# Routing of the second expert layer's first two groups moved into the Mamba steps, and the decay sums as one 512-column matmul

## What was changed

Call 3 (20 tiles) is normalised, turned and given its logits one quad of four tiles at a time in Mamba steps 8 to 12; its routing chain runs on VectorE in steps 13 to 15, and its 40 scatters are issued by GpSimd in steps 15 to 17. Its scratch takes the place of the down-projection weights W2, which are loaded again. Call 4 (28 tiles) is normalised and given its logits in step 15, and its chain runs in steps 16 to 18. Its 56 scatters follow the last Mamba step. The third group's riders go with pairs 4 to 11 instead of 1 to 8. The hardware loop over steps 7 to 14 is written out on all engines. The decay sums go from four 128-column matmuls with the masked steps as weights to one 512-column matmul with the constant triangle as weights. The diff is cut.

```diff
+        XN3 = at("m", [SIZE[3], P])
+        W2F = W2[:, :, :, :].rearrange("p e h c -> p (e h c)")
+        n3 = NE * SIZE[3]
+        R3 = [W2F[:, i * n3:(i + 1) * n3].rearrange("p (a b) -> p a b", b=NE) for i in range(8)]
+        jb3 = W2F[:, 8 * n3:8 * n3 + 2 * PAIRS[3] * NE].rearrange("p (a b) -> p a b", b=NE)
+        CC3 = W2F[:, 2048:2048 + 2 * n3]
+        xnT3 = W2F[:, 2560:2560 + 4 * P]
...
+        RIDE_AT = (1, 4)
+        ROUTE_AT = 8
+        SCATTERED_IN = {QUADS - 1: (0, 9), QUADS: (9, 13), QUADS + 1: (13, SIZE[3])}
+        def xn_tile(c, t):
+            return XN3[:, t, :] if c == 3 else XN[:, t if c == 4 else BEGIN[c] + t, :]
+        def lists(c):
+            return R3 if c == 3 else R
...
                         if f == 1:
-                            sp.wait_ge(m_fx, QUADS)
+                            sp.wait_ge(tiles_known, c + 1)
+                            sp.dma_start(W2[:, :, :, :], w2p).then_inc(s_w1, DMAS)
+                            sp.wait_ge(m_s, QT * QUADS)
                         sp.wait_ge(scattered[c], DMAS * 2 * SIZE[c])
                         for u in range(TR):
                             slots_load(c, u, u)
...
+            def scatter(c, t0, t1):
                 g = c % GROUPS
-                pool.wait_ge(placed, c + 1)
-                if g == 2:
-                    pool.wait_ge(rider_xn, RIDE0[c // GROUPS + 1])
-                else:
-                    pool.wait_ge(xn_ready, QUAD0[c + 1])
-                if c < GROUPS:
-                    pool.wait_ge(s_zero[c], DMAS)
-                for t in range(SIZE[c]):
+                if t0 == 0:
+                    pool.wait_ge(placed, c + 1)
+                    if g == 2:
+                        pool.wait_ge(rider_xn, RIDE0[c // GROUPS + 1])
+                    else:
+                        pool.wait_ge(xn_ready, QUAD0[c + 1])
+                    if c < GROUPS:
+                        pool.wait_ge(s_zero[c], DMAS)
+                for t in range(t0, t1):
                     for w in range(2):
                         pool.indirect_dma_start(
                             out=xs[c], out_offset=bass.IndirectOffsetOnAxis(ap=pos[g][:, w, t:t + 1], axis=0),
-                            in_=XN[:, BEGIN[c] + t, :], in_offset=None).then_inc(scattered[c], DMAS)
+                            in_=xn_tile(c, t), in_offset=None).then_inc(scattered[c], DMAS)
...
-                pool.tensor_tensor(SLH[i % 2], rep(LOW, HEADS), bc(DA[u][:, 4 * i:4 * i + 4], P), ALU.mult
+                pool.tensor_tensor(SLH[i % 2], rep(TRI, HEADS), bc(DA[u][:, 4 * i:4 * i + 4], P), ALU.mult
...
+                if k >= QUADS - 1:
+                    scatter(3, *SCATTERED_IN[k])
...
-                scatter(c)
-                scatter(c + 1)
+                if f == 0:
+                    scatter(c, 0, SIZE[c])
+                scatter(c + 1, 0, SIZE[c + 1])
                 gather_first(c)
-                scatter(c + 2)
+                scatter(c + 2, 0, SIZE[c + 2])
...
-                    for k in range(-1, LATE + 1):
-                        step(k, k % 2, True, k >= 0, k >= 1, k >= 2)
-                    with pool.Fori(0, (QUADS - 2 - LATE) // 2) as b:
-                        own.enter(b, POOL_PER)
-                        for u in (1, 0):
-                            step(2 * b + LATE + (2 - u), u, True, True, True, True)
-                        own.leave((QUADS - 2 - LATE) // 2)
-                    step(QUADS - 1, 1, False, True, True, True)
-                    step(QUADS, 0, False, False, True, True)
-                    step(QUADS + 1, 1, False, False, True, True)
+                    for k in range(-1, QUADS + 2):
+                        step(k, k % 2, k < QUADS - 1, 0 <= k < QUADS, k >= 1, k >= 2)
...
+                if c == 3:
+                    act.wait_ge(logits_done, q)
+                    act.activation(xnT3, psA[:, :], ACT.Copy).then_inc(xnt_ready, 1)
+                else:
+                    wait(act, logits_done, q - 1)
+                    act.activation(xnT[q % 2], (psR if c == 4 else psTr[q % 2])[:, :], ACT.Copy).then_inc(xnt_ready, 1)
...
+                if late:
+                    normalise(4, 0)
                 if now:
                     xt_(k, 1)
+                if late:
+                    copy_xn(4, 0)
+                    normalise(4, 1)
...
+                if early:
+                    normalise(3, m)
...
+                bank = psTr[q % 2]
+                if c == 3:
+                    pe.wait_ge(m_sz, QT * (ROUTE_AT + m + 1) + 3)
+                    bank = psA
+                if c == 4:
+                    pe.wait_ge(m_ex, QT * QUADS - 1)
+                    pe.wait_ge(xnt_ready, q)
+                    bank = psR
...
+                rows, at_, bank = xnT[q % 2], GTILES * m * NE, psL
+                if c == 3:
+                    rows, at_, bank = xnT3, 288, psS
+                    pe.wait_ge(m_s, QT * (ROUTE_AT + m) + 3)
+                if c == 4:
+                    at_, bank = 288 + GTILES * m * NE, psS
+                    pe.wait_ge(m_s, QT * (QUADS - 1) + (1, 1, 2, 3, 3, 3, 3)[m])
...
+            def counts(c):
+                n = NE * SIZE[c]
+                pe.wait_ge(chosen, c + 1)
+                oh = lists(c)[4][:, 0:SIZE[c], :].rearrange("p a b -> p (a b)")
+                bank, at_ = psC, 256
+                if c == 3:
+                    pe.wait_ge(m_sz, QT * QUADS - 1)
+                    bank, at_ = psA, n
+                if c == 4:
+                    pe.wait_ge(m_s, QT * QUADS)
+                    bank, at_ = psS, n
+                pe.matmul(bank[:, 0:n], UP, oh, start=True, stop=True)
+                pe.matmul(bank[:, at_:at_ + n], ONE, oh, start=True, stop=True).then_inc(counted, 1)
...
-                for h in range(HEADS):
-                    last = pe.matmul(R[:, h * P:(h + 1) * P], SLH[i % 2][:, h, :], TRI, start=True, stop=True)
-                last.then_inc(m_r, 1)
+                pe.matmul(R[:, :], LOW, SLH[i % 2].rearrange("p h l -> p (h l)"), start=True, stop=True).then_inc(m_r, 1)
...
+                    if 0 <= k + 2 - ROUTE_AT < SIZE[3] // GTILES:
+                        pe.wait_ge(xnt_ready, QUAD0[3] + k + 3 - ROUTE_AT)
...
+                if early:
+                    turn_xn(3, m)
+                if k == ROUTE_AT + 6:
+                    counts(3)
...
-                for g in range(2):
-                    route(GROUPS * f + g)
-                if f == 0:
-                    fold()
-                    pe.wait_ge(s_w1, DMAS * 3)
+                pe.wait_ge(s_w1, DMAS * (3 + f))
...
+            def keep_logits(c, m0, m1):
+                dve.wait_ge(logits_done, QUAD0[c] + m1)
+                n = NE * GTILES * (m1 - m0)
+                link(dve.tensor_tensor(lists(c)[0][:, GTILES * m0:GTILES * m1, :],
+                                       psS[:, 288:288 + n].rearrange("p (a b) -> p a b", b=NE),
+                                       rep(sm("bg"), GTILES * (m1 - m0)), ALU.add))
...
+                first, second, third = (k == ROUTE_AT + 5 + i for i in range(3))
+                drain, drained = k == QUADS, k == QUADS + 1
...
+                if first:
+                    chain(3, 0)
+                if drain:
+                    chain(4, 0)
...
+                if drain:
+                    chain(4, 1)
+                    chain(4, 2)
+                if drained:
+                    chain(4, 5)
+                    dve.wait_ge(counted, 5)
+                    chain(4, 6)
+                    chain(4, 7)
+                if k == QUADS + 2:
+                    chain(4, 11)
+                    chain(4, 12)
+                    chain(4, 13)
...
+                if k == ROUTE_AT - 1:
+                    layer_norm(0, SIZE[3], 1)
+                if k == QUADS - 2:
+                    layer_norm(BEGIN[4], SIZE[4], 1)
...
-                else:
-                    route(3)
-                    route(4)
...
-                    layer_norm(0, BEGIN[5], 2)
```

More of the change, by code:

```diff
@@ L54 @@
 MAGIC = float(0x5F3759DF)
-POOL_PER, DVE_PER = 62, 53
 LN_EPS, RMS_EPS = 1e-5, 1e-6
@@ L205, in macaron @@
         CV = at("m", [NX, QT * P])
-        XC = [at("m", [4, QT * P]) for _ in range(2)]
-        U = at("m", [QT, P])
         UN = at("m", [QT, P])
         UT = [at("m", [3 + QT * P]) for _ in range(2)]
+        XC = [at("m", [4, QT * P]) for _ in range(2)]
         SZ = [at("m", [QT, 256]) for _ in range(2)]
@@ L323, in since @@
                 return None
-            return j + (PAIRS[c - 1] if c % GROUPS == 1 else 0) - (SIZE[GROUPS * f + 2] // 2 + 1)
+            return j + (PAIRS[c - 1] if c % GROUPS == 1 else 0) - (SIZE[GROUPS * f + 2] // 2 + RIDE_AT[f])
         EXP_AT, GAP_AT, COUNT_AT = 3, 10, 10
-        LONG = tuple(-(-(SIZE[GROUPS * f + 2] // 2 + 20 - PAIRS[GROUPS * f]) // TR) for f in range(2))
+        LONG = tuple(-(-(SIZE[GROUPS * f + 2] // 2 + RIDE_AT[f] + 19 - PAIRS[GROUPS * f]) // TR) for f in range(2))
```

(160 more changed lines are left out.)

71 lines of the change are left out of this document (55 added, 16 removed).

## The computation

```python
def _L0_ffn_ref(x, W1, b1, W2, b2, Wg, bg):       # 8 experts, 512 hidden, top 2
    gate_scores = jax.nn.softmax(jnp.einsum('btc,ce->bte', x, Wg) + bg, axis=-1)
    h = jax.nn.relu(jnp.einsum('btc,ech->bteh', x, W1) + b1)
    expert_out = jnp.einsum('bteh,ehc->btec', h, W2) + b2
    topk_scores, topk_idx = jax.lax.top_k(gate_scores, TOP_K)
    top_probs = jax.nn.softmax(topk_scores, axis=-1)
    sel = jnp.take_along_axis(expert_out, topk_idx[..., None], axis=2)
    return jnp.sum(sel * top_probs[..., None], axis=2)
...
x = x + 0.5 * _L0_ffn_ref(_layernorm(x), ...)
x = x + _L0_attn_ref(_layernorm(x), ...)   # rmsnorm, mamba2 (scan with L = exp(segsum(A))), then a gated MLP
x = x + 0.5 * _L0_ffn_ref(_layernorm(x), ...)
```

## The kernel as it stood

| | |
|---|---|
| median of 3 runs | 1551.94 us (1550.75 to 1552.97) |
| the profiled execution's own time, and its span | 1551.4 us, 1549.5 us |
| busy: PE, weight loads, DVE, ACT, POOL | 1292.7, 1126.5, 1005.1, 824.5, 770.2 us |
| mean granted TensorE clock | 0.933 |

### Its profile

One profiled execution on the slowest core, in us unless ns is written; L12 is line 12 of the kernel. 1 busy time (PEld: TensorE's weight loads), 2 busy tenths in 40 slices (PEclk: granted clock), 3 DMA queues, 4 the chain that ended last, 5 costly groups with the idle time before them and its releaser, 6 DMA issues. The chain is left out here.

```text
span 1549.5 us, 34173 instructions
## 1 busy us (share of the span) xinstructions
PE 1292.7 (83%) x9115; PEld 1126.5 (73%) x9116; DVE 1005.1 (65%) x3131; ACT 824.5 (53%) x2094; POOL 770.2 (50%) x1169
## 2 busy tenths in 40 slices
PE   4489999999567889997999999997760999999960
PEld 4379999999355676775767777775450999999960
DVE  6734554777487688888888888886353455447552
ACT  4346666665444555664656566662440566666630
POOL 0776376174635643443444444441137751771766
PEclk9999999999778899999999999999955999999985
DMA  9533343243000000000000000000002332442452
GB/s 348 235 102 113 92 120 118 79 122 93 24 8 14 14 15 1 1 1 1 1 2 0 1 0 1 0 0 1 0 23 65 104 107 79 124 120 83 122 163 76
DMA packets 119155, 99.80 MB, mean 64 GB/s; under 512 B 13552, under 2 KB 107760, under 8 KB 118640
## 3 DMA queue, kind: packets, MB, share of 16 engines
q1 hardware_dynamic: 102640, 64.72, 13.8%
q0 software_dynamic: 16384, 33.59, 7.6%
HBM read 47.40 MB, written 50.86 MB: 63 GB/s over the span
## 5 line engine op out<-in xcount | busy, mean ns | idle before, releaser
L428 POOL DMA_INDIRECT arena<-ys,pos x256 | 245.0, 957 | 231.0 <-DMA ys<-arena 149.5
L416 POOL DMA_INDIRECT xs<-arena,pos x256 | 246.5, 963 | 158.2 <-issue 77.4
L923 PE MATMUL bank<-arena 128*128 128x128 f32 x2432 | 299.8, 277 | 2.3 <-ACT arena L616 2.3
L948 PE MATMUL bank<-W,arena 128*128 x2432 | 296.6, 275 | 1.0 <-DVE arena L1435 1.0
L1435 DVE TENSOR_SCALAR arena<-bank,arena 128x128 f32<-128x128 f32 x608 | 171.2, 344 | 188.5 <-PE bank L923 145.7
L923 PEld LDWEIGHTS bank<-arena 128*128 128x128 f32 x2432 | 286.6, 194 | 3.8 <-ACT arena L616 3.8
L948 PEld LDWEIGHTS bank<-W,arena 128*128 128x128 f32 x2432 | 283.5, 192 | 1.3 <-issue 1.3
L625 ACT ACTIVATE arena<-W 128x516 f32 x304 | 177.2, 641 | 64.0 <-ACT arena L631 43.7
L631 ACT ACTIVATE arena<-bank,arena 128x128 f32<-128x128 f32 x608 | 172.5, 374 | 2.5 <-PE bank L923 2.5
L616 ACT ACTIVATE arena<-bank 128x256 f32<-128x256 f32 (+1 forms) x152 | 62.0, 408 | 195.8 <-PE bank L907 163.0
L1454 DVE TENSOR_TENSOR arena<-bank,B 128x128 f32<-128x128 f32 x304 | 73.9, 284 | 68.9 <-PE bank L948 66.6
(11 more groups left out here) (216 smaller groups left out, 2413.0 us busy)
## 6 DMA issues: line engine op xcount, KB each, us to landing
arena<-xs SPq DMA_DIRECT2D x152, 128.0 KB
ys<-arena SPq DMA_DIRECT2D x152, 128.0 KB
xs<-arena SPq DMA_DIRECT2D x1, 4096.0 KB, 27.9
xs<-arena,pos POOLq DMA_INDIRECT x256, 2.2
arena<-ys,pos POOLq DMA_INDIRECT x256, 2.5
out<-X SPq DMA_DIRECT2D x8, 512.0 KB, 5.3
xs<-arena SPq DMA_DIRECT2D x1, 3072.0 KB, 35.8
xs<-arena SPq DMA_DIRECT2D x1, 2560.0 KB, 13.3
```

The lines of the kernel that those rows point to most:

```text
L416: pool.indirect_dma_start(out=xs[c], out_offset=bass.IndirectOffsetOnAxis(ap=pos[g][:, w, t:t + 1], axis=0), in_=XN[:, BEGIN[c] + t, :], i ...
L428: pool.indirect_dma_start(out=rows[:, w, :], out_offset=None, in_=ys[c], in_offset=bass.IndirectOffsetOnAxis(ap=pos[c % GROUPS][:, w, t:t ...
L923: last = pe.matmul(psHid[par][a][:, h * P:(h + 1) * P], w1c[2 * r + a][:, h * P:(h + 1) * P], xT[par][:, a * P:(a + 1) * P], start=True, s ...
L948: last = pe.matmul(psOut[par][:, a * P:(a + 1) * P], Hh[par][:, h, a * P:(a + 1) * P], W2[:, ds(e[a], 1), h, :], start=(h == 0), stop=(h = ...
```

## Forecast, written ahead of the run

The prediction saw one serial path between Mamba and the second expert layer, a gap of 82.4 us. Sum: 1552 - 75 + 20 - 5 = 1492, with the written-out loop 1488 us, range 1466 to 1512.

## On the chip

The edit saved 1.5% of the run time.

The changed kernel took 1529.17 us (median of 4 runs, 1526.09 to 1531.13) against 1551.35 us before: a ratio of 0.985, 95% interval 0.9837 to 0.9864. That is 22 us faster; 64 were forecast, and the time lies above the range.

A forecast was written before the change was run, and what follows sets the result against it.

The forecast's parts named there:

- The gap: Between last Mamba quad and first expert matmul: moving call 3's route and scatters out removes about 75 of 82.4 us.
- Call 4 in the last steps: Drain of Mamba: the 28-tile chain keeps VectorE busy about 15 us, the drain has idle time; counted as 10 us added.
- Call 3 in steps 7 to 15: Mamba steps 8 to 15: turns, logits and the chain of call 3 add 10 us.
- Decay and loop: Mamba: one decay matmul saves 7 us at most, counted as 5; writing the loop out may take 1492 to 1488.
- The strongest way to end slower: Steps 8 to 17: each added in-order wait stalls all engines, 8 us or more a step, giving some 1560 us; slower 0.04.

## Looking back

### Why the gain was a third of the forecast

The change moves the routing of two groups of tiles, call 3 (20 tiles) and call 4 (28 tiles), from the gap behind the Mamba block into the Mamba steps, which are counted here from one write of finished rows on VectorE to the next.

**The main cause: Mamba took back 62 us.** Measured against a kernel with the loop written out and the new decay alone, the time from the first to the last finished Mamba quad rose from 546.5 to 608.6 us. The forecast had 20 us there, 10 for each call. With call 4's routing put back behind Mamba it was 576.3 us, so call 3's routing cost 29.9 us and call 4's 32.3. The forecast started from the time that the chains keep VectorE busy, and read that for call 4 from a stretch that cuts off the chain's start: the chain takes 17.2 us of VectorE (from 1155.23 to 1175.51 us before the change), not 15. What it had no term for cost more: the layer norms in VectorE's queue in steps 7 and 14, behind which TensorE waits, and the clock that TensorE loses after such a wait.

**The gap: right.** The forecast said that about 75 us of the 82 between the last Mamba quad and the first expert matmul would go. Counted from the start of the quad's last write, 83.1 us became 6.3, 76.8 less. It laid all of this to call 3, but with call 4's routing still behind Mamba the gap was 37.6 us, so call 3 closed 45.5 and call 4 the other 31.3. The scatters do lie in idle time of GpSimd: moving 26 of the 40 out of steps 15 and 16 left those steps at 61.4 and 20.7 us and only made the gap 32.8 us longer.

**Call 4 in the last steps: wrong, and the reason for half of the miss.** The forecast counted 10 us for call 4 in the drain, the last Mamba steps, in which engines have idle time. Taken out again, call 4's routing gave back 32.3 us in Mamba and cost 31.3 us behind it, and the kernel took 1529.4 us, as with it (1529.2). So the second half of the change gained nothing. The chain that the forecast had priced was cheap: in steps 16 and 17 it gave VectorE 13.8 us more to do and lengthened them by 1.9 us. But step 14 grew from 38.0 to 50.7 us and step 15 from 44.0 to 61.5. In step 14 TensorE waits 4.8 us for VectorE, whose queue is held by the norm of 28 tiles for 5.7 us, then 2.4 us for the rows that ScalarE normalises, and is busy 5.5 us longer, with four matmuls more and the clock at 0.87 in place of 1.00. Each turn of call 4 puts such a wait for ScalarE at the head of TensorE's queue, with Mamba's own matmuls behind it; the seven of them were 10.6 us. With the turns reading rows that need no normalising, all work kept, the kernel took 1518.2 us (four executions, 1513.8 to 1525.1), 11.0 less. In the fastest of them, which was profiled, steps 14 and 15 fell by 15.1 us, 9.6 of it because the same 439 matmuls took 77.2 us instead of 86.8: the clock read 0.93 and 0.95 in these steps, and 0.87 and 0.85 with the wait. So a third to a half of the 32.3 us was these waits, together with the clock. The rest goes with what stays: the wait of 4.8 us behind the norm, which stands in both kernels, and the turns, copies and logits; it was not split further.

The Trainium skill, page "TensorE: Matmul & The Clock Gate", section "Part 1: The HAM clock gate", says that the array falls to 1.2 GHz when it has been idle and returns to 2.4 GHz once it is busy. The trace agrees: the clock was 0.50 from 1055 to 1065 us, after a wait of 4.8 us, and 32 matmuls that began there took 5.62 us against 3.84 at the full clock.

**Call 3 in steps 7 to 15: wrong in size.** The forecast had 10 us for turns, logits and chain; it was 29.9: 7.8 in step 7, 9.0 in steps 8 to 12, 5.2 in step 13, 6.1 in step 15, and 1.8 net in steps 14, 16 and 17. Step 7 holds only the norm of 20 tiles, which the forecast did not count. In the full steps TensorE is busy for 37.4 of 38.6 us and VectorE for 33.5, and a piece in one place of VectorE's queue is paid in full: computing the norms twice lengthened step 7 by 3.4 us for 3.3 us of added work. In the changed kernel step 7 grew by 8.0 us: TensorE waits 4.5 us for VectorE behind the norm, and its same 200 matmuls take 40.9 us at a clock of 0.93 instead of 37.4 at 1.00. The other steps were not taken apart. Call 3 still pays, because it closes more than it costs: 29.9 us in Mamba against a gap that fell from 83.1 to 37.6.

**Decay and loop: the sum near, the terms wrong.** The forecast gave 5 us to the decay as one matmul and "a little" (4 us) to the loop. The two together made Mamba 6.6 us shorter and the kernel 1547.4 us, ratio 0.9961. In steps written out in both kernels the decay gave some 0.15 us a step; its matmuls, of as many columns as before, were busy 71.4 us in that kernel in place of 75.6, and 74.0 in the changed one, whose clock is lower in places. The steps of the former loop fell by 8.4 us, and the last three grew by 2.4, at a clock of 0.91 instead of 0.95.

The sum with what was measured: -76.8 for the gap, +62.2 for both routings inside Mamba, -6.6 for decay and loop, and -1.8 for what lies ahead of the first finished quad (-2.85, within what it moves between runs) and behind the gap (+1.04, where the third group's riders now go with later pairs; it was not taken apart): -23.0, the difference of the spans. **The strongest way to end slower** that the forecast named was that each in-order wait stalls all engines, 8 us or more a step, and pays the gap back. That is the mechanism seen in steps 7, 14 and 15, which grew by 8 us or more in part through such waits and the clock; but steps 8 to 12 grew by 1.8 us each, and the whole did not undo the gain.

### What to carry to other kernels

Work moved from a gap into a pipelined loop is paid in the step that receives it. Price it there by its time in the queue of its own engine, as far as another engine waits behind it, plus every wait that it puts at the head of an in-order queue with other work behind it, plus the clock that TensorE loses after such a wait. The idle share of an engine says little: VectorE took 13.8 us of chain in two of the last steps for 1.9 us, while a norm of 5.7 us in one piece, in a step where it had been busy for 33.6 of 38.0 us, stopped TensorE for 4.8. Each part that is moved has to be held against the gap that it closes alone: the first part closed 45.5 us for 29.9, the second 31.3 for 32.3.

### What the runs showed of the hardware

A hardware loop of two long steps, with its bookkeeping, cost about 0.9 us a step over the same code written out, as an estimate: steps 7 to 13 took 39.1 to 40.5 us in it and 38.2 to 38.6 without it, of which the decay, changed in the same run, has some 0.15.

A two-input operation of VectorE was held up by one of GpSimd that ran at the same time. In the changed kernel a product of 128x128 elements that takes 0.29 us alone took 1.02 us beside a GpSimd product of 1.04 us. VectorE's timeline, and then GpSimd's:

```profile
1060.09 1.02 DVE L1727 TENSOR_TENSOR arena<-arena,CST 128x128 f32<-128x128 f32 x1
...
1073.99 0.29 DVE L1727 TENSOR_TENSOR arena<-arena,CST 128x128 f32<-128x128 f32 x1
```

```profile
1059.93 1.04 POOL L541 TENSOR_TENSOR arena<-arena 128x512 f32<-128x512 f32 x1 [0.37 <-POOL arena L525]
```

The Trainium skill, page "SBUF — State Buffer", section "SBUF: two separate sides", says that such a pair shares a port that one of them holds for its whole instruction; the trace agrees, as both ended within 0.2 us of each other (1061.11 and 1060.97). In the norm of 20 tiles four of the 19 small operations took 0.92 to 1.06 us beside GpSimd's products, and the others 0.18 to 0.20.
